# Two layer normalisations in a row, done as one and moved from VectorE to ScalarE, in the first attention of a two-layer macaron block on one Trainium2 core

## The chip, the cores and the metric

The kernel runs on one core of one Trainium2 chip. The metric is device microseconds (us) of one execution. Below, PE is TensorE, DVE is VectorE, ACT is ScalarE, POOL is GpSimd and SP is the engine whose queue issues plain DMAs. Each engine takes its instructions strictly in the order in which the program writes them, and semaphores tie the engines together.

## The reference, cut to what matters

The program is a block of six sublayers over x with 16 x 256 rows of 128 numbers. Two layers each add half a mixture-of-experts feed-forward, an attention, and half a feed-forward again. The change lies in the second sublayer and in the end of the first.

```python
def _layernorm(x, axis=-1, eps=1e-05):
    m = jnp.mean(x, axis=axis, keepdims=True)
    v = jnp.var(x, axis=axis, keepdims=True)
    return (x - m) / jnp.sqrt(v + eps)
...
x = x + 0.5 * _L0_ffn_ref(_layernorm(x, axis=-1), ...)
x = x + _L0_attn_ref(_layernorm(x, axis=-1), ...)
x = x + 0.5 * _L0_ffn_ref(_layernorm(x, axis=-1), ...)
...
def _L0_attn_ref(hidden_states, ...):
    h = _layernorm(hidden_states, gamma, beta)      # the second normalisation of the same rows
    query, keys, values = h @ Wq + bq, h @ Wk + bk, h @ Wv + bv
    query_weight = softmax((query @ Wqa + bqa) * inv_sqrt_d)
    pooled_query = cumsum(query_weight * query) / scaling
    mixed_keys = pooled_query * keys
    keys_weight = softmax((mixed_keys @ Wka + bka) * inv_sqrt_d)
    pooled_keys = cumsum(keys_weight * mixed_keys) / scaling
    return pooled_keys * values
```

The rows that enter this attention are normalised twice: once by the block, once by the attention itself, the second time with gamma and beta.

## The kernel before, in words

The 4096 rows are 8 groups of 512 rows (4 tiles of 128 rows, one row per partition). Everything stays on the chip between sublayers. The first feed-forward takes 11 chunks `k` per group: PE multiplies the group into a gate and an up product (three products each, with operands split into a high and a low part), ACT applies silu (L606), DVE multiplies twice (L1422, L1435), ACT makes the high part (L593), POOL the low part (L463, `lo = work - hi`), and PE adds the down product. Group 8 of it (`to=0` in the code) carries, between its chunks, the normalisations for groups 0 and 1 of the attention.

The attention (functions `attn0` of each engine, `step0` of POOL) takes one group `n` per step, with the second softmax of group n-1 in the same step as the first softmax of group n. In one step PE does, in this order: the query product `start_a0` (L907), the pooling of group n-1 (L1054, L1055), the keys (L910), transposes, the logits of the mixed keys of n-1 (`mixed_keys`, the first of three L1037 of a step), the logits of n (the second L1037), the values (the third L1037), the transposes of the normalised rows of group n+1 (`ahead`, L799 on `xn`), and `pool_keys` of n-1 (L1069 to L1071), which waits for softmax weights.

DVE's list of a step is written out by hand in `attn0.step`: the first of the two normalisations of group n+1 (L1235 on `x_sb`), `mix` (L1490), the statistics of the result (L1218, L1224, `ve` in L1230), the two row maxima with a scaling each (`maximum`: L1470, then L1473 on four numbers per partition), the second normalisation (L1235 on `xn`), the softmax weights of n-1 and of n (`weights`: L1478, then four L1484 each), the statistics of group n+2 (`norms_head`), and `update` (L1496, L1499).

ACT in a step copies the query and the keys with their bias, makes two high parts of expert weights for a later sublayer (L708), does the exponentials of both softmaxes (L693), copies the values and applies gamma and beta to the transposed rows (L577). POOL turns `ve` into `rstd` by a power (L439) twice per group, and makes the two low parts of the expert weights (L482, 128 x 512 each), as soon as their high parts are there.

```python
for k in (0, 1):                                    # POOL, step0
    pool.wait_ge(s_w12h, n * 2 + k + 1)
    ...
    nc.gpsimd.tensor_tensor(experts[:, one, low], experts_raw[:, one, low], experts[:, one, high].bitcast(F32),
                            ALU.subtract).then_inc(s_w12l, 1)
```

Of the kernel before, what the change touches and what calls it, by code (L numbers as in the profile page):

```python
# [27 lines left out]
TILES = 4  # L28
# [58 lines left out]
def program(nc, x_in, small_in, sel_in, w0_in, w1_in, w2_in, bias_in, ids_in, out):  # L87
# [4 lines left out]
    with ExitStack() as ctx:  # L92
# [157 lines left out]
        A0N = ("ln", "ln_of_1", "one", "two", "ve1", "rstd1", "ve2", "rstd2", "xn", "T", "hT", "q", "k", "qt", "v", "qT", "kT", "l1",  # L250
# [179 lines left out]
        def _(pool):  # L430
# [10 lines left out]
            def scale_and_shift(m, p):  # L441
                power(s_ve, s_rstd, m, p)
                pool.wait_ge(s_rstd, m + 1)
                nc.gpsimd.tensor_tensor(shift[:, p, :], minus_m[:, p, :], rstd[:, p, :], ALU.mult).then_inc(s_shift, 1)
# [5 lines left out]
            def ffn0(m, r, g, p, nxt, to):  # L450
                for k in range(N0):
# [13 lines left out]
                if to == 0:  # L465
                    power(a0["ve2"], a0["rstd2"], 1, 1)
# [81 lines left out]
        def _(act):  # L548
# [25 lines left out]

            def ahead0(n, p):
# [11 lines left out]
            def back0(m, r, g, p, nxt, to):  # L587
# [7 lines left out]
                def normed(m, g, p):  # L595
                    act.wait_ge(s_shift, m + 1)
                    for j in range(TILES):
                        last = A(xn[:, p, j:j + 1, :], tile_of(g, j), ACT.Identity, bias=shift[:, p, j:j + 1],
                                 scale=rstd[:, p, j:j + 1])
                    last.then_inc(s_xn, 1)  # L600

                kind, mn, rn, gn, pn = nxt or (None,) * 5
                for k in range(N0):
# [7 lines left out]
                    if nxt and k == 2:  # L611
                        normed(mn, gn, pn)
# [75 lines left out]
            def attn0():  # L688
# [8 lines left out]
                def step(n, p, second, norm):  # L697
# [4 lines left out]
                    if not second:  # L702
                        ahead0(n + 1, 1 - p)

# [492 lines left out]
        def _(dve):  # L1197
# [179 lines left out]
            def layer_norms(n, p):  # L1377
                yield from norms_head(n, p)
                yield
                yield from norms_rest(n, p)  # L1380

            def norms_head(n, p):
                yield from variance(norm_chain(a0, n, 5), lambda j: tile_of(n, j), p)
# [512 lines left out]
```

## Time and profile before

| what | us |
|---|---|
| median of the runs shown (3) | 1231.08 |
| lowest and highest | 1226.64, 1231.61 |
| the profiled execution's own time | 1229.75 |
| its span, first to last instruction | 1228.0 |
| DVE busy in the span | 856.2 (70%) |
| PE busy in the span | 1010.6 (82%) |
| POOL busy in the span | 644.9 (53%) |
| ACT busy in the span | 637.6 (52%) |

Times of rows are microseconds from the start of the span. A row of the timeline has the start, the busy time, the engine, the line, the operation, what is written and read, and how many instructions were merged into it; in brackets stands the idle time of the engine before it and what ended it. The first feed-forward ends and the attention begins at about 245 us; the attention's last group leaves at about 364 us.

### The profile page before, as it was taken

The page shows a single profiled execution, that of the slowest core. Times are in us where ns is not written, and L with a number is a line of the kernel's source. Part 1 is how long each engine was busy: PE and PEld are TensorE (multiplying, and loading weights), DVE is VectorE, ACT ScalarE, POOL GpSimd, SP SyncE. Part 2 cuts the span into 40 slices and gives each one's busy share as a digit, 9 for nine tenths or more (in the row PEclk, how much of TensorE's full clock was granted, in tenths as well). Part 3 has the DMA queues.
Part 4 walks back from the last instruction along what each step waited for, and adds up shares of the span by engine and source line. Part 5 has one row for each costly group of instructions (what it writes and reads, how often), then busy time and mean ns, then how long its engine had stood idle before and what let it go on. Part 6 is the DMA issues. An engine that isn't in the chain of part 4 may idle for free.

```text
span 1228.0 us, 17114 instructions
## 1 busy us (share of the span) xinstructions
PE 1010.6 (82%) x4796; PEld 795.3 (65%) x4796; DVE 856.2 (70%) x2688; ACT 637.6 (52%) x1255; POOL 644.9 (53%) x599
## 2 busy tenths in 40 slices
PE   4999999877789999999566499997388863999980
PEld 3778888656567788877344377775166652777760
DVE  6777777868967777775553477766488843777764
ACT  4656555455535655555111276665366621676763
POOL 1666666623316656665477356556116664465661
PEclk9999999989989999999555599999689975999995
DMA  9950000000000000000011566662311115567636
GB/s 334 414 228 0 0 0 0 1 1 0 1 1 1 1 1 0 0 0 1 18 51 51 204 225 236 232 235 80 107 35 34 36 40 203 202 226 250 222 112 218
DMA packets 44919, 122.80 MB, mean 100 GB/s; under 512 B 8240, under 2 KB 21168, under 8 KB 38960
## 3 DMA queue, kind: packets, MB, share of 16 engines
q1 hardware_dynamic: 34864, 101.24, 23.1%
q0 software_dynamic: 9984, 20.73, 5.3%
q8 instruction: 30, 0.49, 0.2%
q14 instruction: 41, 0.34, 0.1%
HBM read 31.25 MB, written 42.27 MB: 60 GB/s over the span
## 4 chain that ended last, share of the span: by engine, by line
PE 26%; POOL 16%; DVE 13%; issue 11%; DMA 9%; ACT 6%; DVEq 0%; POOLq 0%; ACTq 0%; SPq 0%
DMA y_rows<-ysb,to_row 8%; POOL slot_rows L498 6%; POOL y_rows L518 6%; PE bank L793 4%; PE bank L794 4%; PE bank L795 4%; PE bank L799 3%; POOL lo L463 3%; DVE lo L1776 2%; PE bank L1143 1%; DVE xn L1235 1%; DMA y_pairs<-y_rows 1%; PE bank L1134 1%; PE bank L1039 1%; DVE work L1484 1%
## 5 line engine op out<-in xcount | busy, mean ns | idle before, releaser
L463 POOL TENSOR_TENSOR lo<-work,hi 128x512 fp32r<-128x512 f32 (+1 forms) x176 | 227.3, 1291 | 179.7 <-ACT hi L593 179.7
L518 POOL DMA_INDIRECT y_rows<-ysb,to_row x184 | 187.1, 1017 | 159.2 <-DVE ysb L1745 115.4
L593 ACT ACTIVATE hi<-work 128x512 fp32r<-128x512 f32 (+1 forms) x176 | 111.0, 631 | 103.2 <-DVE work L1435 102.8
L498 POOL DMA_INDIRECT slot_rows<-row,pos x128 | 125.0, 977 | 61.6 <-issue 34.6
L1422 DVE TENSOR_TENSOR work<-work,bank 128x512 f32<-128x512 f32 (+1 forms) x176 | 120.2, 683 | 50.6 <-ACT work L606 45.7
L793 PE MATMUL bank<-xh,w_high 128*128 128x512 f32 (+1 forms) x352 | 141.3, 402 | 2.5 <-ACT work L606 1.5
L1776 DVE TENSOR_TENSOR lo<-work,hi 128x512 fp32r<-128x512 f32 x184 | 126.7, 690 | 21.5 <-ACT hi L673 18.1
L795 PE MATMUL bank<-xh,w_low 128*128 128x512 f32 (+1 forms) x352 | 139.6, 397 | 0.0
L794 PE MATMUL bank<-xl,w_high 128*128 128x512 f32 (+1 forms) x352 | 139.3, 396 | 0.0
L671 ACT ACTIVATE work<-bank,staged 128x512 f32<-128x512 f32 x184 | 129.7, 706 | 8.4 <-PE bank L795 8.1
L1435 DVE TENSOR_TENSOR work<-work,bank 128x512 f32<-128x512 f32 (+1 forms) x176 | 120.2, 683 | 11.2 <-DVE work L1422 1.1
L439 POOL TENSOR_TENSOR rstd<-ve,mhalf 128x4 f32<-128x4 f32 x56 | 58.0, 1036 | 124.3 <-DVE ve L1230 124.0
L606 ACT ACTIVATE work<-bank 128x512 f32<-128x512 f32 (+1 forms) x176 | 102.4, 592 | 30.5 <-PE bank L795 30.4
L652 ACT ACTIVATE xh<-bank 128x512 fp32r<-128x512 f32 x46 | 27.5, 598 | 138.8 <-PE bank L799 138.8
L793 PE MATMUL bank<-xh,staged 128*128 128x512 f32 x184 | 81.9, 445 | 3.2 <-DVE xl L1738 3.1
L793 PE MATMUL bank<-hi,staged 128*128 128x512 f32 x184 | 74.7, 406 | 7.1 <-DVE lo L1776 6.6
L793 PEld LDWEIGHTS bank<-xh,w_high 128*128 128x128 f32 (+1 forms) x352 | 66.3, 188 | 17.7 <-ACT work L606 2.3
L795 PEld LDWEIGHTS bank<-xh,w_low 128*128 128x128 f32 (+1 forms) x352 | 66.1, 188 | 15.9
L794 PEld LDWEIGHTS bank<-xl,w_high 128*128 128x128 f32 (+1 forms) x352 | 66.3, 188 | 14.8
L793 PE MATMUL bank<-hi,w_high 128*128 128x512 f32 (+1 forms) x176 | 71.7, 407 | 5.1 <-POOL lo L463 4.6
L794 PE MATMUL bank<-xl,staged 128*128 128x512 f32 x184 | 74.1, 403 | 0.0
L795 PE MATMUL bank<-xh,staged 128*128 128x512 f32 x184 | 74.1, 402 | 0.0
(223 smaller groups left out, 2355.1 us busy)
## 6 DMA issues: line engine op xcount, KB each, us to landing
staged<-experts SPq DMA_DIRECT2D x46, 1028.0 KB, 5.0
slot_rows<-row SPq DMA_DIRECT2D x1, 19008.0 KB, 51.3
xg<-slot_rows SPq DMA_DIRECT2D x46, 264.0 KB, 4.0
y_pairs<-y_rows SPq DMA_DIRECT2D x16, 512.0 KB, 5.1
experts_raw<-w_all SPq DMA_DIRECT2D x2, 2048.0 KB, 14.1
y_rows<-ysb,to_row POOLq DMA_INDIRECT x184, 2.4
w_raw<-w_all SPq DMA_DIRECT2D x4, 520.0 KB, 7.4
slot_rows<-row,pos POOLq DMA_INDIRECT x128, 2.3
```

Of the source, the lines that this page charges most:

```text
L463: nc.gpsimd.tensor_tensor(lo[0:M, n, :], work[0:M, 1, n, :], hi[0:M, n, :].bitcast(F32), ALU.subtract).then_inc(s_ul, 1)
L498: nc.gpsimd.indirect_dma_start(to, bass.IndirectOffsetOnAxis(pos[:, q % ROW_RING, j, k:k + 1], 0), row[:, q % ROW_RING, j, :], None).then_ ...
L518: nc.gpsimd.indirect_dma_start(y_rows[:], bass.IndirectOffsetOnAxis(to_row[:, t % 4, b:b + 1], 0), ysb[:, t % 2, b, :], None).then_inc(m_s ...
L593: A(hi[0:M, n, :], work[0:M, 1, n, :], ACT.Copy).then_inc(s_uh, 1)
L606: A(work[0:M, 0, slot0(p, k), :], GATE[(p + k) % 2][0:M, :], ACT.Silu).then_inc(s_silu, 1)
L671: A(work[:, 0, n % RING, :], RINGB[n % RING][:], ACT.Gelu, bias=b).then_inc(m_he, 1)
L793: MM(dst, w_hi, x_hi, start=start, stop=False)
L794: MM(dst, w_hi, x_lo, start=False, stop=False)
L795: return MM(dst, w_lo, x_hi, start=False, stop=stop)
L1422: V.tensor_tensor(S, S, UP[(p + k) % 2][0:M, :], ALU.mult).then_inc(s_t, 1)
L1435: V.tensor_tensor(U, S, CB2[(p + min(k, PAIRS)) % 2][0:M, :], ALU.mult).then_inc(s_u, 1)
L1776: V.tensor_tensor(l, he, h.bitcast(F32), ALU.subtract).then_inc(m_lo, 1)
```

## The change

The two normalisations become one. If v is the variance of the rows, the second normalisation sees the variance v / (v + eps), so both together are (x - m) times the power -1/2 of v + eps(v + eps), which is v(1 + eps) + eps^2. DVE now only takes the statistics and writes two rows of four numbers, `minus_m` and `ve`. POOL makes `rstd` by the power and `shift = minus_m * rstd`. ACT applies both to the rows (four activations of 128 x 128 per group, the function `normed`). The statistics of group n+2 stand now behind the two maxima and ahead of the softmax weights. POOL's two low parts of the expert weights wait for the second scaled maximum of the step (`a0["d1"]`).

```diff
+            def attn0_scale(n, p):
+                scale_and_shift(n, p, a0["ve1"], a0["rstd1"], a0["shift"])
...
                     if k == 5 and to == 0:
-                        power(a0["ve1"], a0["rstd1"], 0, 0)
-                        power(a0["ve1"], a0["rstd1"], 1, 1)
-                    if k == 10 and to == 0:
-                        power(a0["ve2"], a0["rstd2"], 0, 0)
+                        attn0_scale(0, 0)
+                        attn0_scale(1, 1)
...
-                if to == 0:
-                    power(a0["ve2"], a0["rstd2"], 1, 1)
...
             def step0(n, p, second, norm):
-                if norm and second:
-                    power(a0["ve2"], a0["rstd2"], n + 1, 1 - p)
-
+                pool.wait_ge(a0["d1"], n + 1)
                 for k in (0, 1):
...
-                        power(a0["ve1"], a0["rstd1"], n + 2, p)
+                        attn0_scale(n + 2, p)
...
+            def normed(m, g, p, shift_sem, done):
+                act.wait_ge(shift_sem, m + 1)
+                for j in range(TILES):
+                    last = A(xn[:, p, j:j + 1, :], tile_of(g, j), ACT.Identity, bias=shift[:, p, j:j + 1],
+                             scale=rstd[:, p, j:j + 1])
+                last.then_inc(done, 1)
...
+                    if to == 0 and k in (7, 8):
+                        normed(k - 7, k - 7, k - 7, a0["shift"], a0["xn"])
...
                     if not second:
                         ahead0(n + 1, 1 - p)
+                    elif norm:
+                        normed(n + 1, n + 1, 1 - p, a0["shift"], a0["xn"])
...
+            def two_norms_head(n, p):
+                yield from variance(norm_chain(a0, n, 2), lambda j: tile_of(n, j), p)
+                V.tensor_scalar(minus_m[:, p, :], mv[:, p, :, 0], -1.0, None, ALU.mult)
+                V.tensor_scalar(ve[:, p, :], mv[:, p, :, 1], 1.0 + EPS, EPS * EPS, ALU.mult, ALU.add).then_inc(a0["ve1"], 1)
...
                 def step(n, p, second, norm):
                     one, two = Chain(dve, s["one"], n * 2), Chain(dve, s["two"], (n - 1) * 4)
-                    norms = norms_rest(n + 1, 1 - p) if second and norm else iter(())
-                    some(norms, 1)
                     if second:
                         mix(n - 1, 1 - p)
-                    some(norms, 3)
-                    if second:
                         all_of(maximum(two, n - 1, 1 - p, "l2", "d2"))
                     all_of(maximum(one, n, p, "l1", "d1"))
-                    all_of(norms)
-                    if not norm:
+                    if norm:
+                        first = isinstance(n, int) and n == GROUPS - 2
+                        all_of(stats(Chain(dve, r0["chain"], GROUPS * K0C), GROUPS, 0, 0) if first else two_norms_head(n + 2, p))
+                    else:
                         norm_of(GROUPS, 0, 0)
                     if second:
                         all_of(weights(two, n - 1, 1 - p, "e2", "mixt", "w2"))
                     all_of(weights(one, n, p, "e1", "qt", "wq"))
-
-                    if norm:
-                        first = isinstance(n, int) and n == GROUPS - 2
-                        all_of(stats(Chain(dve, r0["chain"], GROUPS * K0C), GROUPS, 0, 0) if first else norms_head(n + 2, p))
-                    else:
+                    if not norm:
                         split(GROUPS, 0)
```

What this does to the order on DVE, in step n = 5 of the attention (written out, not in the loop). Before, from the maximum of group n on (`a0_l1` is PE's logits, `a0_e2` ACT's exponentials of group n-1, `st`, `mv` and `ve` the statistics):

```order
L1470 TENSOR_REDUCE mx<-bank 128x4 [waits a0_l1]
L1473 TENSOR_SCALAR mx<-mx 128x4 [waits a0_one]
L1235 TENSOR_SCALAR xn<-xn,mv,rstd 128x128 [waits a0_rstd2]
L1235 TENSOR_SCALAR xn<-xn,mv,rstd 128x128 x3
L1478 RECIPROCAL rinv<-rsum 128x4 [waits a0_e2]
L1484 SCALAR_TENSOR_TENSOR work<-work,rinv,bank 128x128 [waits a0_mixt,a0_two]
L1484 SCALAR_TENSOR_TENSOR work<-work,rinv,bank 128x128 x3
```

The same place now (L1451 and L1454 are the former L1470 and L1473, L1459 and L1465 the former L1478 and L1484):

```order
L1451 TENSOR_REDUCE mx<-bank 128x4 [waits a0_l1]
L1454 TENSOR_SCALAR mx<-mx 128x4 [waits a0_one]
L1219 BN_STATS st<-x_sb 128x6 x4
L1223 MEMSET hold 128x1 [waits a0_ln]
L1225 BN_AGGR mv<-st 128x2 x4
L1380 TENSOR_SCALAR minus_m<-mv 128x4 [waits a0_ln]
L1381 TENSOR_SCALAR ve<-mv 128x4
L1459 RECIPROCAL rinv<-rsum 128x4 [waits a0_e2]
L1465 SCALAR_TENSOR_TENSOR work<-work,rinv,bank 128x128 [waits a0_mixt,a0_two]
L1465 SCALAR_TENSOR_TENSOR work<-work,rinv,bank 128x128 x3
```

Between the maximum and the weights stood four normalising instructions; there stand now the statistics, which end with two instructions on four numbers per partition.

POOL in steps 5 and 6, before (`s_w12_high` is ACT's high part):

```order
L439 TENSOR_TENSOR rstd<-ve,mhalf 128x4 [waits a0_ve2]
L482 TENSOR_TENSOR experts<-experts_raw,experts 128x512 [waits s_w12_high] x2
L439 TENSOR_TENSOR rstd<-ve,mhalf 128x4 [waits a0_ve1]
L439 TENSOR_TENSOR rstd<-ve,mhalf 128x4 [waits a0_ve2]
L482 TENSOR_TENSOR experts<-experts_raw,experts 128x512 [waits s_w12_high] x2
```

And now, where `a0_d1` is the scaled maximum of group n:

```order
L479 TENSOR_TENSOR experts<-experts_raw,experts 128x512 [waits s_w12_high,a0_d1]
L479 TENSOR_TENSOR experts<-experts_raw,experts 128x512 [waits s_w12_high]
L439 TENSOR_TENSOR rstd<-ve,mhalf 128x4 [waits a0_ve1]
L444 TENSOR_TENSOR shift<-minus_m,rstd 128x4 [waits a0_rstd1]
L479 TENSOR_TENSOR experts<-experts_raw,experts 128x512 [waits s_w12_high,a0_d1]
```

The low parts start at the instruction that on DVE stands right ahead of the statistics; one power of each step has gone, and the power that is left stands behind the low parts and is followed by `shift`.

## Rows read from the trace of the kernel before

**Rows 1.** Busy time in the attention's six full steps: PE, PEld, DVE, ACT, POOL, clock, DMA

```profile
262.00:344.00 82.00, 64.10 (x379) 51.01 (x380) 71.09 (x268) 37.99 (x131) 27.55 (x25) 0.94 0.00 1
```

**Rows 2.** Timeline, end of the last feed-forward group and the attention's first product

```profile
237.79 0.40 PE L795 MATMUL bank<-xh,w_low 128*96 128x512 f32 x1
...
240.67 0.68 DVE L1422 TENSOR_TENSOR work<-work,bank 96x512 f32<-96x512 f32 x1
...
242.15 0.63 ACT L593 ACTIVATE hi<-work 96x512 fp32r<-96x512 f32 x1 [0.81 <-DVE work L1435]
...
242.65 1.00 POOL L439 TENSOR_TENSOR rstd<-ve,mhalf 128x4 f32<-128x4 f32 x1
243.62 1.26 POOL L463 TENSOR_TENSOR lo<-work,hi 96x512 fp32r<-96x512 f32 x1
243.68 3.31 DVE L1235 TENSOR_SCALAR xn<-xn,mv,rstd 128x128 f32<-128x128 f32 x8 [1.56 <-POOL rstd L439]
...
245.88 1.08 PE L799 MATMUL bank<-small_sb,xn 128*128 128x128 f32 x4 [1.91 <-DVE xn L1235]
...
248.04 1.93 PE L907 MATMUL bank<-xT,attn_sb 128*128 128x512 f32 x2
```

**Rows 3.** Timeline, one steady step of the attention (n = 4), PE, DVE and POOL

```profile
300.79 1.12 PE L910 MATMUL bank<-xT,attn_sb 128*128 128x512 f32 x2 [0.32 <-DVE x_sb L1499]
...
302.63 0.50 PE L1037 MATMUL bank<-brow,sel 128*128 128x512 f32 x1 [0.28 <-DVE attn L1490]
...
305.03 2.49 POOL L482 TENSOR_TENSOR experts<-experts_raw,experts  x2
...
306.35 1.20 DVE L1473 TENSOR_SCALAR mx<-mx 128x4 f32<-128x4 f32 x1
...
308.62 0.66 PE L799 MATMUL bank<-small_sb,xn 128*128 128x128 f32 x4 [1.92 <-DVE xn L1235]
308.69 1.12 DVE L1484 SCALAR_TENSOR_TENSOR work<-work,rinv,bank 128x128 f32<-128x128 f32 x4
...
309.86 0.49 PE L1069 MATMUL bank<-work,attn_sb 128*128 128x128 f32 x2 [0.59 <-DVE work L1484]
...
310.97 0.87 DVE L1218 BATCH_NORM_STATS2 st<-x_sb 128x6 f32 x4
...
312.29 0.17 DVE L1230 TENSOR_SCALAR ve<-mv 128x4 f32<-128x4 f32 x1
```

**Rows 4.** Timeline, DVE instructions on four numbers beside POOL's 128x512 subtractions

```profile
238.80 1.26 POOL L463 TENSOR_TENSOR lo<-work,hi 128x512 fp32r<-128x512 f32 x1 [0.96 <-ACT hi L593]
238.86 1.23 DVE L1230 TENSOR_SCALAR ve<-mv 128x4 f32<-128x4 f32 x1
...
253.22 2.49 POOL L482 TENSOR_TENSOR experts<-experts_raw,experts 128x512 fp32r<-128x512 f32 x2 [7.38 <-ACT experts L708]
...
254.21 0.32 DVE L1473 TENSOR_SCALAR mx<-mx 128x4 f32<-128x4 f32 x1
```

**Rows 5.** Timeline, the first logits of steps 1, 6 and 7 on PE

```profile
262.29 0.50 PE L1037 MATMUL bank<-brow,sel 128*128 128x512 f32 x1 [1.51 <-DVE attn L1490]
...
328.85 0.50 PE L1037 MATMUL bank<-brow,sel 128*128 128x512 f32 x1 [0.19 <-DVE attn L1490]
...
343.88 0.47 PE L1037 MATMUL bank<-brow,sel 128*128 128x512 f32 x1
```

**Rows 6.** Three stretches, their granted TensorE clock third from the end; columns as in rows 1

```profile
243.30:250.00 6.70, 4.79 (x12) 2.65 (x11) 3.17 (x8) 1.37 (x2) 2.54 (x3) 0.50 0.00 0
...
270.60:273.90 3.30, 3.30 (x10) 2.09 (x10) 2.95 (x14) 0.61 (x1) 1.01 (x1) 0.50 0.00 0
...
335.50:342.20 6.70, 6.12 (x19) 4.83 (x20) 4.52 (x21) 1.65 (x3) 1.69 (x2) 0.50 0.00 0
```

**Rows 7.** Timeline, four normalising instructions of one group on DVE and on ACT

```profile
195.11 1.65 ACT L598 ACTIVATE xn<-x_sb,shift,rstd 128x128 f32 x4 [0.69 <-POOL shift L444]
...
229.75 1.12 DVE L1235 TENSOR_SCALAR xn<-x_sb,mv,rstd 128x128 f32<-128x128 f32 x4 [0.16 <-POOL rstd L439]
```

More of the change, by code:

```diff
@@ L248, in program @@
         m_yb = [sem(f"m_y_loaded{b}") for b in range(Y_RING)]
-        A0N = ("ln", "ln_of_1", "one", "two", "ve1", "rstd1", "ve2", "rstd2", "xn", "T", "hT", "q", "k", "qt", "v", "qT", "kT", "l1",
+        A0N = ("ln", "ln_of_1", "one", "two", "ve1", "rstd1", "shift", "xn", "T", "hT", "q", "k", "qt", "v", "qT", "kT", "l1",
                "d1", "vc", "e1", "wq", "pool", "mixed", "l2", "mixt", "d2", "e2", "w2", "pk")
@@ L439, in power, with scale_and_shift @@
                 nc.gpsimd.tensor_tensor(rstd[:, p, :], ve[:, p, :], mhalf[:], ALU.pow).then_inc(s_done, 1)
[L441 to L444, printed above, removed]
+            def scale_and_shift(m, p, ve_sem=s_ve, rstd_sem=s_rstd, shift_sem=s_shift):
+                power(ve_sem, rstd_sem, m, p)
+                pool.wait_ge(rstd_sem, m + 1)
+                nc.gpsimd.tensor_tensor(shift[:, p, :], minus_m[:, p, :], rstd[:, p, :], ALU.mult).then_inc(shift_sem, 1)
+            def attn0_scale(n, p):
+                scale_and_shift(n, p, a0["ve1"], a0["rstd1"], a0["shift"])
             def route_exp(r):
@@ L593, in high @@
                     A(hi[0:M, n, :], work[0:M, 1, n, :], ACT.Copy).then_inc(s_uh, 1)
[L595 to L600, printed above, removed]
                 kind, mn, rn, gn, pn = nxt or (None,) * 5
@@ L1427, in back0 @@
                             some(routing, 2)
-                    if to == 0 and 6 <= k < N0 - 1:
-                        some(norms, 1)
                     dve.wait_ge(s_cb, r * (PAIRS + 1) + min(k, PAIRS) + 1)
@@ L1446, in back0 @@
                     if to == 0 and k == 0:
-                        norms = in_turns(layer_norms(0, 0), layer_norms(1, 1))
+                        norms = in_turns(two_norms_head(0, 0), two_norms_head(1, 1))
                         dve.wait_ge(s_xo, m)
                     if to == 0:
-                        some(norms, 1 if k < N0 - 1 else 2)
+                        some(norms, 2)
             def finish(m, r, g):
@@ L1502, in step @@
                     one, two = Chain(dve, s["one"], n * 2), Chain(dve, s["two"], (n - 1) * 4)
-                    norms = norms_rest(n + 1, 1 - p) if second and norm else iter(())
-                    some(norms, 1)
                     if second:
                         mix(n - 1, 1 - p)
-                    some(norms, 3)
-                    if second:
                         all_of(maximum(two, n - 1, 1 - p, "l2", "d2"))
                     all_of(maximum(one, n, p, "l1", "d1"))
-                    all_of(norms)
-                    if not norm:
+                    if norm:
+                        first = isinstance(n, int) and n == GROUPS - 2
+                        all_of(stats(Chain(dve, r0["chain"], GROUPS * K0C), GROUPS, 0, 0) if first else two_norms_head(n + 2, p))
+                    else:
                         norm_of(GROUPS, 0, 0)
```

20 lines of the change are left out of this document (1 added, 19 removed).

## The prediction

> **What bounds the kernel now.** I read the page first: its 40 slices show that DVE is busier around the first attention than PE, then the busy time by stretch, then the timeline of single steps. Only two places are touched: the end of the last feed-forward group together with the attention's start (237 to 262 us) and the attention's steps (262 to 364 us). In the six steps from 262 to 344 DVE works 71.1 of 82.0 us, PE 64.1 [rows 1]. But no engine is full, so what counts is the chain inside a step. In a steady step [rows 3] PE waits four times: 0.32 us for DVE's update, 0.28 for `mix`, 1.92 for the normalised rows of the next group, 0.59 for the softmax weights. The last two come from one piece of DVE's list: the scaled maximum L1473, an instruction on four numbers, took 1.20 us since POOL's two low parts (2.49 us from 305.03) ran beside it, then came the second normalisation, then the weights at 308.69. The start of the attention is bound differently [rows 2]: PE has nothing left, and waits 1.91 us for rows that went through POOL's last power and DVE's second normalisation.
>
> **The end of the feed-forward and step 0.** Before, DVE squeezes two groups' normalisations between the last chunks. The last up product ended at 238.2 (237.79 + 0.40), but DVE multiplied by it only at 240.67 [rows 2]. With those instructions gone I let the multiplication start at 238.3, 2.4 us earlier. From it to the start of the low part before: two multiplications of 0.68, the high part ends at 242.15 + 0.63 = 242.8, and POOL then spent until 243.62 on a power that the change has taken away. So the low part can start 2.1 us behind the multiplication, at 240.4, and end (1.26) at 241.7. PE's three down products and the query product follow: about 242.4 in place of 248.04. **Gain 5.6 us.** ACT pays for it with 2 x 1.65 us at chunks 7 and 8 [rows 7]; the same four activations stand in every other group at chunk 2, and I count 0.2 us of delay, so 5.4. PE ran at half clock there (0.50 from 243.3 to 250.0) [rows 6]; L907 took 1.93 us for two products. Fewer waits should spare most of that: 0.8. In step 0 the statistics of group 2 now stand ahead of the weights, which costs about 0.9 (the stall priced below), but the 1.51 us that PE waited for `mix` in step 1 [rows 5], because a normalisation stood in front of `mix`, goes. Entry: -5.4 - 0.8 + 0.9 - 1.5 = **-6.8 us** at the first row of rows 5, and -5.5 if the clock falls once while PE waits in step 0, which I take.
>
> **A step.** The two normalisations (2 x 1.12, rows 7), a set of statistics (about 1.5, the 1.32 us from L1218 to L1230 and 0.17 of it) and a power leave DVE and POOL. DVE falls from about 12.7 to 9 us a step, and ACT, which works 38.0 of 82 us [rows 1], takes 1.65. The Trainium skill, ScalarE: Activation LUTs, section Rules for kernel authors, says that add and multiply belong on VectorE, which is faster per element: by that rule the move loses. The rows agree on the size, 1.65 against 1.12; if it stood on the path it would cost 0.53 x 7 = 3.7 us more. It doesn't: ACT does it a whole step before PE transposes those rows.
>
> Now the chain from the maximum on, with the clock of rows 3. L1473 starts at 306.35, takes 0.17 now that POOL is idle (L1230 on the same four numbers, rows 3), and ends at 306.52. That is what POOL waits for: its low parts run from about 306.8 to 309.3 (2.49). The statistics start at 306.5 and reach `minus_m` and `ve` 1.32 us later, at 307.8, in the middle of the low parts. An instruction of that very shape, L1230, took 1.23 us when POOL's low part had started 0.06 us earlier [rows 4], and ended with it. So **the stall moves from the maximum to the statistics**: `ve` ends at about 309.35, the reciprocal follows, and the weights start at 309.5 in place of 308.69: 0.8 us later. PE then gains back its waits of 0.32 and 0.28, since `update` and `mix` have no normalisation ahead of them. Net +0.2 us a step at the same clock.
>
> The unknown term is PE's clock. PE's waits of 1.92 and 0.59 become one: the transposes of the next rows need no wait any more, PE is through at 307.4, and the weights are complete at 309.5 + 1.1, so it stands still for 3.2 us. In the last full step the same row of PE came 15.03 us after its predecessor, where the five steps ahead of it took (328.85 - 262.29) / 5 = 13.31 [rows 5]: there the clock was at half, 1.2 GHz, from 335.5 to 342.2 [rows 6], right after one more of these waits of 1.9 us. So such a fall costs 1.7 us. Of the six waits of these steps two were followed by half clock, the other one a short stretch from 270.6 to 273.9 [rows 6]; a wait of 3.2 us in one piece should bring it more often. Bounds: never (steps of 13.5, six of them 81.1, -0.5 against the 81.6 of rows 5) and always (15.2, 91.3, +9.7). I take five of six, nearer the upper end, since waits of 1.9 us sufficed twice: 81.1 + 5 x 1.7 = 89.6, **+8.0 us**.
>
> **The last step.** It has no statistics; the four normalising instructions of the next feed-forward (1.12 us undisturbed, rows 7) stand behind the maximum, now beside the two low parts. DVE gets at most one of them in between the two, so the weights behind them wait for nearly all of 2.49 us more. Bounds 0 and 2.5; I take **+2.2 us**, as every such pair in rows 3 and 4 was stalled or shifted.
>
> Sum: -5.5 + 8.0 + 2.2 = +4.7 us on the profiled execution's 1229.75, so **1234.5 us**. That execution lies 1.3 us under the median of the runs, 1231.08; its span is 1228.0. A measurement of this kernel tells about 0.5% (6.2 us) from no change, and this lies within.
>
> **The rivals.**
>
> *The clock holds.* PE waits longer but in one piece, with dense work around it, and the clock falls no oftener than before. For it: four of the six waits of 1.9 us did not lower it. Against it: two did, and the merged one is longer [rows 6]. The Trainium skill, TensorE: Matmul & The Clock Gate, section Part 1, names idleness as what lets the clock fall: read strictly, a PE that works between its waits keeps it, and by that rule this rival is the outcome. The two falls of rows 6 speak against the strict reading. Time: -6.8 - 0.5 + 2.2 = -5.1, 1224.6 us. Chance 0.22.
>
> *No stall on the statistics.* DVE's two small instructions slip in where POOL goes from the first low part to the second. For it: the L1473 at 254.21 took only 0.32, and ended between POOL's two [rows 4]. Against it: there it was one instruction, here the second, `ve`, stands behind `minus_m` and finds POOL's second part running. Then the weights start at 308.3, 0.4 us before they did, and with 0.6 gained back a step takes 12.3: six take 73.8, -7.8; with -7.7 at the entry and nothing at the end, 1214.3. If it happens in half of the steps, about 1221. Chance 0.15.
>
> *Slower.* The merged wait drops the clock in every step and PE, which has no spare wait left to hide it behind, pays more than the 1.7 us of rows 5: in the 6.7 us at half clock [rows 6] it lost up to 3.3 us of work, of which the waits of 0.32 and 0.28 hid some. At 2.7 a step takes 16.2, six 97.2, +15.6; the last step pays too, +3, and the entry -4.5: +14 at the worst, 1239 to 1243. It decides as soon as a fall costs over 2.3 us and none of the steps escapes. Chance 0.18.
>
> The forecast keeps 0.45: 1229 to 1239.
>
> **How the numbers follow.** Faster by over 0.5% is below 1224.9: the whole second rival (0.15), half of the first (0.11) and a little of the forecast's lower edge (0.04): 0.30. Slower is above 1237.2: the third (0.18) and about a fifth of the forecast (0.10): 0.28. Within 0.5%: 0.42. The range of 8 in 10 reaches from the second rival's upper half to the third's end: 1218 to 1243.
>
> **What would show it.** In the changed kernel: the first query product near 242.4; the scaled maxima at 0.17 us in every step; `minus_m` or `ve` at over a microsecond beside POOL's low parts; one PE wait of about 3 us ahead of L1069 and none ahead of the transposes; half clock in most steps; the last step's normalisation stretched from 1.1 to over 3 us. If `ve` takes 0.17 throughout, or the clock stays at 2.4 GHz, the forecast is wrong on the slow side. If the query product comes later than 245, the entry's gain was misjudged.

## The result and the profile after

The changed kernel takes 1219.64 us (median of 6 runs, 1219.00 to 1220.79) where the kernel before took 1229.94 beside it (6 runs, 1226.64 to 1234.80): a ratio of 0.9913, with a 95% interval of 0.9896 to 0.9930. It is faster by 0.9%. The forecast was 0.4% slower, 1234.5 us; the time lies in the range (1218 to 1243), by the second rival, which had a chance of 0.15.

The profiled execution's span is 1218.0 us against 1228.0. I cut both at the same instructions: the first logits of the mixed keys of step 1 and of the last step (L1037 before, L1038 after), and the last `mix` (L1490 before, L1471 after). For the kernel before, [rows 5] has the first two; its last `mix` and the three rows of the changed kernel:

```profile
353.22 0.69 DVE L1490 TENSOR_TENSOR attn<-bank,attn 128x512 f32<-128x512 f32 x1
...
255.91 0.48 PE L1038 MATMUL bank<-brow,sel 128*128 128x512 f32 x1
...
332.09 0.48 PE L1038 MATMUL bank<-brow,sel 128*128 128x512 f32 x1
...
344.85 0.69 DVE L1471 TENSOR_TENSOR attn<-bank,attn 128x512 f32<-128x512 f32 x1 [0.23 <-PE bank L1056]
```

| stretch | before | after | difference | predicted |
|---|---|---|---|---|
| start to the logits of step 1 | 262.29 | 255.91 | -6.4 | -5.5 |
| six steps | 81.59 | 76.18 | -5.4 | +8.0 |
| last step to the last `mix` | 9.34 | 12.76 | +3.4 | +2.2 |
| the rest | 874.8 | 873.2 | -1.6 | 0 |

The rest is code that the change doesn't touch. Between all the profiled executions of this study it varies from 871 to 878 us, also between kernels that are alike, so 1.6 us there mean nothing. Single times of the runs carry this too.

The timeline of the changed kernel, end of the feed-forward, to be read beside [rows 2]:

```profile
238.22 0.68 DVE L1406 TENSOR_TENSOR work<-work,bank 96x512 f32<-96x512 f32 x1 [0.26 <-PE bank L796]
...
240.81 1.26 POOL L464 TENSOR_TENSOR lo<-work,hi 96x512 fp32r<-96x512 f32 x1 [0.82 <-ACT hi L597]
240.84 0.60 PE L800 MATMUL bank<-small_sb,xn 128*128 128x128 f32 x4
...
242.91 1.02 PE L908 MATMUL bank<-xT,attn_sb 128*128 128x512 f32 x2
```

DVE now multiplies as soon as the up product is there (0.26 us idle), the last low part starts at 240.81, the transposes of the normalised rows run without a wait, and the query product starts at 242.91, at full clock (1.02 us for two products where [rows 2] had 1.93).

The timeline of the changed kernel, a steady step (n=3), to be read beside [rows 3]. Its row of POOL holds both low parts; the fence behind it is the same view of POOL alone, from 286.36 on, and shows the second one by itself:

```profile
284.60 0.17 DVE L1454 TENSOR_SCALAR mx<-mx 128x4 f32<-128x4 f32 x1
284.75 0.87 DVE L1219 BATCH_NORM_STATS2 st<-x_sb 128x6 f32 x4
285.08 2.50 POOL L479 TENSOR_TENSOR experts<-experts_raw,experts  x2 [9.60 <-DVE mx L1454]
286.07 0.30 DVE L1380 TENSOR_SCALAR minus_m<-mv 128x4 f32<-128x4 f32 x1
286.29 0.16 DVE L1381 TENSOR_SCALAR ve<-mv 128x4 f32<-128x4 f32 x1
286.56 1.12 DVE L1465 SCALAR_TENSOR_TENSOR work<-work,rinv,bank 128x128 f32<-128x128 f32 x4
287.73 0.49 PE L1070 MATMUL bank<-work,attn_sb 128*128 128x128 f32 x2 [2.34 <-DVE work L1465]
```

```profile
286.30 1.27 POOL L479 TENSOR_TENSOR experts<-experts_raw,experts  x1
```

The maximum takes 0.17 us, as forecast. `minus_m` starts 0.99 us after POOL's first low part and takes 0.30 us, 0.13 more than alone: it is held until that part ends. `ve` is recorded from 286.29, a hundredth of a microsecond ahead of POOL's second part, and takes 0.16. The stall that the forecast rests on is not there, in no step: the view of the tile `ve` gives all eight of this line (six in the attention, and two at the end of the feed-forward) as

```profile
L1381 DVE TENSOR_SCALAR ve<-mv x8: 155/159/164, 224.2 to 311.0; 128x4 f32<-128x4 f32 x8
```

with the shortest, the median and the longest in ns. So the weights start 1.96 us after the scaled maximum started (2.34 before, [rows 3]), and PE has one wait of 2.3 us in place of 1.9 and 0.6.

The timeline of the changed kernel, last step:

```profile
335.79 0.17 DVE L1454 TENSOR_SCALAR mx<-mx 128x4 f32<-128x4 f32 x1
335.87 3.02 DVE L1236 TENSOR_SCALAR xn<-x_sb,mv,rstd 128x128 f32<-128x128 f32 x4
336.04 2.51 POOL L479 TENSOR_TENSOR experts<-experts_raw,experts 128x512 fp32r<-128x512 f32 x2 [9.37 <-DVE mx L1454]
...
339.01 1.12 DVE L1465 SCALAR_TENSOR_TENSOR work<-work,rinv,bank 128x128 f32<-128x128 f32 x4
339.04 0.63 PE L800 MATMUL bank<-small_sb,xn 128*128 128x128 f32 x4 [2.89 <-DVE xn L1236]
```

Here the stall is as forecast: four instructions take 3.02 us in place of 1.12 [rows 7].

The granted clock of the changed kernel, by stretch (busy time of each engine, then the clock; the last columns are DMA):

```profile
275.40:278.80 3.40, 3.40 (x11) 2.19 (x10) 1.57 (x3) 0.61 (x1) 0.08 (x1) 0.50 0.00 0
289.00:292.40 3.40, 3.40 (x11) 2.19 (x10) 1.38 (x2) 0.69 (x1) 0.00 (x0) 0.51 0.00 0
312.90:316.30 3.40, 3.40 (x13) 2.61 (x12) 1.90 (x6) 0.02 (x1) 0.59 (x2) 0.51 0.00 0
326.60:330.00 3.40, 3.40 (x11) 2.19 (x10) 1.56 (x3) 0.62 (x1) 0.07 (x1) 0.50 0.00 0
340.20:343.60 3.40, 3.40 (x14) 3.31 (x15) 2.14 (x7) 0.58 (x2) 0.00 (x0) 0.51 0.00 0
```

Four of the six steps contain a stretch at 1.2 GHz (the first four rows), each behind the wait of 2.1 to 2.3 us; the two others have the same wait, of 2.3 us, and no such stretch. From `mix` to `mix` the four take 13.1 to 13.4 us, 13.24 in the mean, the two others 11.6 and 11.9, 11.74 in the mean: a fall costs 1.5 us, where the forecast had 1.7. The fifth row lies in the last step.

### The profile page after: what moved, and what is told of

The parts are those of the page before. It is cut to its first block, busy times and chain, and to the rows that moved or that the text cites. A ratio compares the mean times of both kernels' runs of the same rounds, so it can differ in the third digit from the quotient of the medians.

```text
span 1218.0 us, 17008 instructions
## 1 busy us (share of the span) xinstructions
PE 1006.4 (83%) x4796; PEld 794.2 (65%) x4796; DVE 823.1 (68%) x2552; ACT 648.5 (53%) x1287; POOL 637.3 (52%) x599
## 4 chain that ended last, share of the span: by engine, by line
PE 43%; POOL 16%; DVE 12%; issue 11%; DMA 10%; ACT 7%; POOLq 0%; DVEq 0%; SPq 0%; ACTq 0%
PE bank L794 9%; PE bank L796 8%; PE bank L795 8%; DMA y_rows<-ysb,to_row 8%; POOL slot_rows L495 6%; POOL y_rows L515 6%; PE bank L800 4%; POOL lo L464 4%; PE bank L857 2%; DVE lo L1751 2%; DMA y_pairs<-y_rows 1%; PE bank L1040 1%; PE bank L1135 1%; PE bank L1144 1%; DVE ysb L1720 1%
## 5 line engine op out<-in xcount | busy, mean ns | idle before, releaser
L1751 DVE TENSOR_TENSOR lo<-work,hi 128x512 fp32r<-128x512 f32 x184 | 126.8, 691 | 21.2 <-ACT hi L672 17.6
L439 POOL TENSOR_TENSOR rstd<-ve,mhalf 128x4 f32<-128x4 f32 x48 | 49.6, 1034 | 68.8 <-DVE ve L1231 68.5
```

The lines of the kernel that those rows point to most:

```text
L1751: V.tensor_tensor(l, he, h.bitcast(F32), ALU.subtract).then_inc(m_lo, 1)
```

## The experiments

Theory: the gain is the entry (-6.4) and steps (-5.4) in which the statistics slip past POOL, less the last step; had `ve` been held, the forecast would have come true. The rivals: POOL's wait is what helps; the engine that normalises is what helps; POOL's low parts hold up nothing of weight. Each kernel was compared with the kernel before on the same chip, and chips differ from experiment to experiment: where two experiments are set side by side, the ratios count.

### 1. No wait on POOL

```diff
-                pool.wait_ge(a0["d1"], n + 1)
```

> The changed kernel without POOL's wait for the second scaled maximum; all else stays. Theory A (the wait and the merged normalisation work together: the scaled maximum runs clear of the low parts, and the two small instructions of the statistics pass between POOL's two low parts): without the wait POOL starts some 1.3 us ahead of the scaled maximum, as in rows 3 of before, the maximum takes about 1.2 us again in place of 0.17, and the weights start about 0.7 to 1.0 us later in each of seven steps: +5 to +7 us; the last step, whose normalisation then finds POOL nearly done, gives back about 2: 1222.5 to 1225. Rival B (the wait does nothing; all of the gain is work taken from DVE): 1219.6 within 2 us, the weights where they are. Rival C (the wait only delays POOL and costs time): 1215 to 1217.

Measured: 1218.09 us, ratio 0.9894 (0.9864 to 0.9924), which can't be told from the change itself. Rival B's time holds and theory A missed. Timeline of this kernel, step n=3:

```profile
283.23 2.49 POOL L478 TENSOR_TENSOR experts<-experts_raw,experts  x2 [9.21 <-ACT experts L708]
284.12 0.40 DVE L1453 TENSOR_SCALAR mx<-mx 128x4 f32<-128x4 f32 x1
...
285.75 0.17 DVE L1379 TENSOR_SCALAR minus_m<-mv 128x4 f32<-128x4 f32 x1
285.83 0.17 DVE L1380 TENSOR_SCALAR ve<-mv 128x4 f32<-128x4 f32 x1
...
286.11 1.12 DVE L1464 SCALAR_TENSOR_TENSOR work<-work,rinv,bank 128x128 f32<-128x128 f32 x4
```

POOL waits for ACT's high parts, and ACT now normalises ahead of them, so POOL starts 0.89 us ahead of the maximum and not 1.32 [rows 3]. The maximum loses 0.23, the statistics come when POOL is through, and the weights start 1.99 us after the maximum in place of 1.96. In these steps the wait trades one small stall for another. That the times agree is the sum of two terms, though: the six steps take 78.25 us from `mix` to `mix` (76.42 in the change), five of them with a stretch at half clock, and the last one, where the normalisation takes 1.11 us, 10.29 in place of 13.71.

### 2. The wait alone, in the kernel before

```diff
+                pool.wait_ge(a0["d1"], n + 1)
                 for k in (0, 1):
                     pool.wait_ge(s_w12h, n * 2 + k + 1)
```

> The kernel before with POOL's wait for the second scaled maximum and nothing else of the change. Theory A: the maximum falls from 1.2 to 0.17 us, but the four normalising instructions (128 x 128 each) that stand behind it are now beside the low parts and take about 3.0 us in place of 1.1, so the weights start about 0.9 us later in six steps and 2 in the last: +6 to +8, 1236 to 1238 against 1229.9. Rival B (the wait does nothing): 1229.9 within 2 us. Rival D (the wait is worth the microsecond of the maximum by itself): -6, 1224.

Measured: 1239.96 us, ratio 1.0071 (1.0045 to 1.0097): theory A, a little beyond its span. Timeline, step n=4:

```profile
310.22 0.17 DVE L1474 TENSOR_SCALAR mx<-mx 128x4 f32<-128x4 f32 x1
310.30 3.03 DVE L1236 TENSOR_SCALAR xn<-xn,mv,rstd 128x128 f32<-128x128 f32 x4
310.69 2.55 POOL L483 TENSOR_TENSOR experts<-experts_raw,experts  x2 [1.76 <-DVE mx L1474]
```

The same wait that does nothing in the change costs 0.7% where four large instructions stand behind the maximum.

### 3. The entry alone

The kernel before, with groups 0 and 1 as in the change (their statistics, `attn0_scale` and ACT's `normed` at chunks 7 and 8), the steps as before:

```diff
-                        norms = in_turns(layer_norms(0, 0), layer_norms(1, 1))
+                        norms = in_turns(two_norms_head(0, 0), two_norms_head(1, 1))
...
+                    if to == 0 and k in (7, 8):
+                        normed(k - 7, k - 7, k - 7, a0["shift"], a0["xn"])
```

> The kernel before, with the merged normalisation only for groups 0 and 1 at the end of the feed-forward (statistics on DVE, applied by ACT at chunks 7 and 8); groups 2 to 7 are normalised twice as before, and POOL waits for nothing new. Theory A (the entry's term of the prediction, 5.5 to 6.8 us, stands by itself and the steps are untouched): the first query product near 243, the first product L1490 some 6.8 us earlier, its seven successors in 91.7 us as before: 1229.9 - 6.8 = 1223. Rival B (the end of the feed-forward is bound elsewhere, what is won there is waited for later): 1227 to 1230.

Measured: 1222.12 us, ratio 0.9942 (0.9924 to 0.9960): theory A. Timeline: the query product and the first `mix`, which [rows 2] and the kernel before have at 248.04 and 261.56:

```profile
242.96 1.02 PE L908 MATMUL bank<-xT,attn_sb 128*128 128x512 f32 x2
...
255.45 0.68 DVE L1488 TENSOR_TENSOR attn<-bank,attn 128x512 f32<-128x512 f32 x1
```

Two groups of eight bring 0.4 to 0.8% of the 0.9%. In the trace the entry is 6.1 us. The steps were not quite as before: the seven from the first `mix` take 89.5 us, where the kernel before has 91.7, since the long stretch at half clock of its last full step [rows 6] is missing; shorter ones stand in three other steps. In the change, the last step gives back 3.4 of the 5.4 us that the six steps win.

### 4. The merged normalisation on DVE

The same is done for groups 0 and 1, between the chunks 7 and 8 of the feed-forward; that part of the edit is left out here.

```diff
                     elif norm:
-                        normed(n + 1, n + 1, 1 - p, a0["shift"], a0["xn"])
...
+            def two_norms_rest(n, p):
+                dve.wait_ge(a0["shift"], n + 1)
+                normed(lambda j: tile_of(n, j), p).then_inc(a0["xn"], 1)
...
+                    if second and norm:
+                        two_norms_rest(n + 1, 1 - p)
                     if second:
                         mix(n - 1, 1 - p)
```

> The changed kernel, but the merged normalisation is applied by DVE (four instructions per group, (x - mean) x rstd, at the start of a step and between the chunks 7 and 8 of the last feed-forward group), not by ACT. Theory A (the gain comes from DVE's list getting shorter): 2 x 1.12 us back on DVE in the feed-forward's end, of which 1 to 2 reach the query product, and 1.1 us ahead of the product L1471 in each step, of which 0.3 to 1.0 reach PE: +3 to +7, 1222.5 to 1226.5. Rival E (the merging alone is what helps, the engine makes no difference): 1219.6 within 2. Rival F (the instructions are cheaper on DVE, 1.12 against 1.65 us, so the move to ACT costs): 1215 to 1218.

Measured: 1224.14 us, ratio 0.9953 (0.9927 to 0.9979), in the span of theory A, but its intervals meet those of the change, and the trace shows less: the first `mix` comes at 255.79 (254.73 in the change), the seven steps from it take 90.25 us (90.12). So DVE's 1.1 us ahead of `mix` are not seen in the sum of the steps (the two without a fall take 12.25 and 11.83 us, where the change has 11.90 and 11.57), and only about one microsecond at the entry is; the other 3.3 us of this execution's difference to the change lie behind the attention, in code that is the same. By the trace, most of the gain is the merging, not the engine.

### 5. The last step

```diff
+                if norm:
+                    pool.wait_ge(a0["d1"], n + 1)
+                else:
+                    pool.wait_ge(s_xn, GROUPS + 1)
-                pool.wait_ge(a0["d1"], n + 1)
```

> The changed kernel, but in the last step, which has no statistics, POOL waits for the end of DVE's normalisation of the next feed-forward's rows in place of the scaled maximum. Theory A (the low parts hold up that normalisation, 3.0 us in place of 1.1): it takes 1.1 again, the weights start 1.3 us after the scaled maximum in place of 3.2, the attention ends 1.9 us earlier, up to 3.4 if the clock's fall in that step goes too: 1216 to 1217.7. Rival B (something else sets the end of the last step, so the wait only moves): 1219.6 within 1 us.

Measured: 1216.57 us, ratio 0.9898 (0.9878 to 0.9918), 3.1 us under the change's median: theory A. The interval meets that of the change (0.9896 to 0.9930), so the trace has to carry it: the normalisation takes 1.10 us, the last step 10.29 in place of 13.71 (`mix` to `mix`), at full clock throughout.

### 6. Five small instructions

```diff
-                V.tensor_scalar(minus_m[:, p, :], mv[:, p, :, 0], -1.0, None, ALU.mult)
+                for j in range(TILES):
+                    V.tensor_scalar(minus_m[:, p, j:j + 1], mv[:, p, j, 0:1], -1.0, None, ALU.mult)
```

> The changed kernel with minus_m written by four instructions on one number per partition in place of one on four, so that five small instructions and not two stand behind the statistics when POOL's first low part is running. Theory A1 (at the change from POOL's first to its second instruction only about two instructions of DVE get in, as two of the four 128 x 128 ones did in the last step): the third waits for the end of POOL's second, ve ends about 1.2 us later, the weights follow, +1.2 in six steps and one or two more falls of the clock: 1226 to 1230. Rival A2 (all small ones that wait get in, one behind the other, and POOL's second starts later): +0.45 us in six steps, 1221 to 1223. Rival A3 (nothing is blocked, the 0.30 of minus_m is chance): 1219.6 to 1221.

Measured: 1224.61 us, ratio 0.9953 (0.9932 to 0.9975), between the theories, and the trace shows why: both happen in one execution. Timelines of DVE and of POOL, steps n=1 and n=4:

```profile
259.62 0.34 DVE L1381 TENSOR_SCALAR minus_m<-mv 128x1 f32<-128x1 f32 x4
259.88 0.16 DVE L1382 TENSOR_SCALAR ve<-mv 128x4 f32<-128x4 f32 x1
...
296.40 0.34 DVE L1381 TENSOR_SCALAR minus_m<-mv 128x1 f32<-128x1 f32 x4
296.66 1.26 DVE L1382 TENSOR_SCALAR ve<-mv 128x4 f32<-128x4 f32 x1
```

```profile
259.86 1.31 POOL L479 TENSOR_TENSOR experts<-experts_raw,experts  x1
...
296.62 1.27 POOL L479 TENSOR_TENSOR experts<-experts_raw,experts  x1
```

The rows are those of POOL's second part. A `ve` recorded 0.02 us after it gets through (in step n=2 one at 0.03), one recorded 0.04 us after it is held to its end. Three of the six `ve` beside POOL took 0.16, the others 1.12 to 1.26; two of those came 0.17 to 0.18 us into POOL's second part. And the four on one number per partition were not held at all, though POOL's first part was running.

### 7. The stall forced

```diff
-                V.tensor_scalar(minus_m[:, p, :], mv[:, p, :, 0], -1.0, None, ALU.mult)
+                for j in range(TILES):
+                    V.tensor_scalar(minus_m[:, p, j:j + 1], mv[:, p, j, 0:1], -1.0, None, ALU.mult)
+                for j in range(TILES):
+                    V.tensor_scalar(mx[:, 4 + p, j:j + 1], mv[:, p, j, 0:1], -1.0, None, ALU.mult)
```

> The changed kernel with what the prediction took for granted: eight small instructions (the four columns of minus_m, and four of the same into an unused tile) stand between the statistics and ve, so that ve comes when POOL's second low part is running. Theory P (a stall of ve costs what the prediction said, the weights start about 3.1 us after the scaled maximum in place of 1.95, and the clock falls in nearly all steps): a step without a fall goes from 11.65 to 12.8 us and one with a fall from 13.2 to 14.4; six falls in place of four: +8 to +11, 1227.5 to 1231. Rival H (PE has slack, the wait is hidden): 1219 to 1222.

Measured: 1232.21 us, ratio 1.0013 (0.9996 to 1.0031): theory P, and a little beyond. Timelines of DVE and POOL in step n=3:

```profile
291.79 0.34 DVE L1381 TENSOR_SCALAR minus_m<-mv 128x1 f32<-128x1 f32 x4
292.04 0.33 DVE L1383 TENSOR_SCALAR mx<-mv 128x1 f32<-128x1 f32 x4
292.28 1.02 DVE L1384 TENSOR_SCALAR ve<-mv 128x4 f32<-128x4 f32 x1
...
293.42 1.12 DVE L1468 SCALAR_TENSOR_TENSOR work<-work,rinv,bank 128x128 f32<-128x128 f32 x4
```

```profile
292.02 1.26 POOL L479 TENSOR_TENSOR experts<-experts_raw,experts  x1
```

The weights start 3.1 us after the maximum, PE waits 3.5 us, and all six steps hold a stretch at half clock, two of them one of 6.8 us. From the first `mix` (253.67) to the seventh (343.07) are 89.4 us; the forecast had 89.6 for six steps. The stall is in five of the six: the statistics of the sixth are those of the next feed-forward, which the edit leaves as they are, and that step takes 13.1 us as in the change.

### 8. The same, with the stall avoided

The edit is against experiment 7.

```diff
-                V.tensor_scalar(ve[:, p, :], mv[:, p, :, 1], 1.0 + EPS, EPS * EPS, ALU.mult, ALU.add).then_inc(a0["ve1"], 1)
+                for j in range(TILES):
+                    last = V.tensor_scalar(ve[:, p, j:j + 1], mv[:, p, j, 1:2], 1.0 + EPS, EPS * EPS, ALU.mult, ALU.add)
+                last.then_inc(a0["ve1"], 1)
```

> The kernel of the forced stall (eight one-number instructions ahead of ve), with ve itself written as four instructions on one number per partition. In the forced stall the one-number instructions took 0.33 us for four while POOL's second low part ran, and ve on four numbers 1.02. Theory A (an instruction on one number per partition is not held up by POOL, so ve in four parts runs through in the middle of the second low part): the four parts take about 0.35 us together, the weights start some 2.5 us after the scaled maximum in place of 3.1, PE's wait is 2.9 in place of 3.5, the clock still falls in four to six steps: 1223 to 1228 against 1232. Rival B (ve is held up in whatever form it comes, what passed were instructions that came at the change of POOL's instructions): the first part takes 0.8 or more, weights at 3.1 or later, 1231 to 1235.

Measured: 1225.11 us, ratio 0.9956 (0.9935 to 0.9976): theory A. Three instructions more, and by the ratios 0.6% or 7 us less, because none of the twelve is held, as the timeline of step n=3 shows:

```profile
287.19 0.34 DVE L1381 TENSOR_SCALAR minus_m<-mv 128x1 f32<-128x1 f32 x4
287.44 0.32 DVE L1383 TENSOR_SCALAR mx<-mv 128x1 f32<-128x1 f32 x4
287.68 0.32 DVE L1385 TENSOR_SCALAR ve<-mv 128x1 f32<-128x1 f32 x4
```

### 9. The statistics behind the weights

```diff
                     all_of(maximum(one, n, p, "l1", "d1"))
-                    if norm:
-                        first = isinstance(n, int) and n == GROUPS - 2
-                        all_of(stats(...) if first else two_norms_head(n + 2, p))
-                    else:
+                    if not norm:
                         norm_of(GROUPS, 0, 0)
...
                     all_of(weights(one, n, p, "e1", "qt", "wq"))
+                    if norm:
+                        first = isinstance(n, int) and n == GROUPS - 2
+                        all_of(stats(...) if first else two_norms_head(n + 2, p))
```

> The changed kernel with the statistics of group n+2 behind the softmax weights, where they stood before, not ahead of them; POOL's wait stays. Theory A (what PE waits for ahead of the last product of a step is DVE's list from the maximum to the weights): the weights start 1.3 us after the scaled maximum in place of 1.95, PE's wait there falls from 2.3 to about 1.7 us, and half to all of 0.65 us comes out in each of seven steps, with as many falls of the clock or fewer: 1213 to 1218. Rival B (the statistics only move in front of the update and the next product, PE waits there instead): 1219 to 1221.

Measured: 1212.91 us, ratio 0.9861 (0.9839 to 0.9883): theory A, just past the better end of its span. The waits of PE in the six steps (total, times, longest), here and in the change, and the clock here:

```profile
PE bank L1070 <- DVE work L1465: 8.6, 6, 1.4
PE bank L911 <- DVE x_sb L1480: 2.5, 5, 0.5
```

```profile
PE bank L1070 <- DVE work L1465: 13.6, 6, 2.3
```

```profile
245.00:344.00 99.00, 78.27 (x521) 65.00 (x519) 67.89 (x240) 61.64 (x202) 30.55 (x31) 1.00 0.00 1
```

PE's wait for the weights falls by 0.8 us a step, half of which comes back as a wait for the update, and the clock does not fall once. The steps take 11.1 to 11.9 us. The weights start 1.04 us after the maximum, not 1.3: DVE has time to wait 0.65 us for ACT's exponentials.

### 10. The statistics at the very end

The same move, but behind the update, and with experiment 5.

> The changed kernel with the statistics at the very end of a step, behind the weights and behind the update, and with POOL's wait in the last step on the normalisation. Theory A: the weights start 1.3 us after the scaled maximum, the update is not held up, and the last step is 1.9 to 3.4 us shorter: 0.6 x 6 + 1.9 and more, 1211 to 1215. Rival B (the statistics now stand in front of the product of the next step): 1216 to 1219.

Measured: 1211.91 us, ratio 0.9860 (0.9838 to 0.9882): near the better end of theory A's span, and no better than experiment 9, which lacks the last step's gain. Both happened: the update is no longer late, but the statistics stand in front of `mix`, and PE waits for it, 2.9 us in five steps.

### 11. and 12. Experiment 9 with the last step, and without POOL's wait

Experiment 9 with the edit of experiment 5:

> Statistics behind the weights and, in the last step, POOL's wait on the normalisation: the two edits that each helped, together. Theory A (they act in different steps and add up): steps of 11.1 to 11.9 us as with the first alone, the last one 10.3 in place of 12.6: 1212.9 - 2.3 = 1210.6, within 1.5. Rival B (the low parts, now later in the last step, hold up what follows): 1213 to 1214.

Measured: 1209.85 us, ratio 0.9834 (0.9816 to 0.9851): theory A. The interval meets that of experiment 9, but the trace shows the gains add up: the six steps take 68.6 us there and 68.7 here, the last one 12.6 and 10.7. And experiment 9 with the edit of experiment 1:

> Statistics behind the weights and POOL without its wait for the scaled maximum. Theory A (the wait is worth the few tenths that the scaled maximum loses beside the low parts, and costs 1.9 us in the last step): the maximum takes 0.41 us in place of 0.17, the weights start 1.3 us after it in place of 1.05, seven steps lose at most 0.24 each, the last one gains 2.3: 1211 to 1213. Rival B (with nothing else in the way the stalled maximum lets the clock fall again): 1216 to 1222. Rival C (POOL's early start is worth more than it costs): under 1210.5.

Measured: 1208.23 us, ratio 0.9823 (0.9805 to 0.9842), in the span of rival C, which the interval doesn't tell from theory A, nor the kernel from the one before. The maximum loses up to 0.23 us, but the weights start 1.05 us after it all the same, since ACT's exponentials set that. The wait can go. These two beat both kernels, by 1.7 and 1.8% of the kernel before.

## Why the prediction was wrong

**The entry was right.** The query product was put near 242.4 and came at 242.91; the stretch gained 6.4 us where 5.5 to 6.8 were given. The clock fell once in step 0, as taken (3.4 us at half clock from 251.5); the stall of 0.9 us that was counted there did not come. Experiment 3 shows that this part stands by itself.

**The step that failed** is "the stall moves from the maximum to the statistics": "`ve` ends at about 309.35, ... 0.8 us later". The arrival was right: `minus_m` comes 1.3 us after the maximum, inside the low parts. What was wrong is where inside. POOL starts 0.48 us after the maximum's start, its second part begins 1.22 later, and `minus_m` comes 0.23 us ahead of that and is held for 0.13. The forecast let `ve`, as the second instruction, find POOL's second part running; in the trace it is recorded 0.01 us ahead of that part (over the six steps, from 0.02 ahead to level with it), and gets through. I had the row that shows it [rows 4] and gave it a chance of 0.15, since I took two instructions to be one too many. A margin of a few hundredths of a microsecond can't be read from rows of another step; it called for a higher chance, not for a verdict. That the time came out near the 1221 us which the rival gave for half of the steps is luck: the stall was missing in every step, for which the rival had 1214.3, and the falls of the clock and the last step, which it did not count, brought the rest.

**What hung on it** fell with it: the wait of 3.2 us was 2.3, the falls were four and not five, and the six steps gained 5.4 us where they were to lose 8.0. Experiment 7 puts the failed step back in place, and its seven extra small instructions hide ahead of the held `ve`: 1232.2 us and 89.4 us for six steps, where the forecast said 1234.5 and 89.6; experiment 8, with the same instructions and no stall, takes 81.3, the change 76.4. So it is the late `ve` that separates the forecast from the measurement. That the two sums meet within 0.2 us is in part luck: the five steps with the stall take 14.3 to 17.6 us, where the forecast had 15.2 for one with a fall, and the sixth 13.1.

**A second term was too small.** The forecast gave 0.6 us a step back from `update` and `mix`, the two waits of PE in [rows 3]. In a step without a fall (n=4, the kernel before and the changed one; [rows 3] has the start of the weights before, 308.69) the time from the start of the weights to the next `mix` falls from 6.45 to 4.98 us, about 1.5:

```profile
315.14 0.68 DVE L1490 TENSOR_TENSOR attn<-bank,attn 128x512 f32<-128x512 f32 x1
...
299.88 1.12 DVE L1465 SCALAR_TENSOR_TENSOR work<-work,rinv,bank 128x128 f32<-128x128 f32 x4
...
304.86 0.69 DVE L1471 TENSOR_TENSOR attn<-bank,attn 128x512 f32<-128x512 f32 x1 [0.56 <-PE bank L1056]
```

So the steps without a fall take 11.7 us and not the 12.3 of the second rival. And DVE's load was put at 12.7 us a step; by [rows 1] it is 71.1 of 82.0, or 11.5 in a step of 13.31. Nothing hangs on that figure.

**The last step** was right in kind, a stall of four instructions from 1.1 to 3.0 us, and its size too small, +3.4 where +2.2 was given: the clock fell there as well, which the term did not hold. Experiment 5 takes both back.

**POOL's wait** was taken to be what frees the maximum. It does, but experiment 1 shows that the change has weakened that stall already by another way, ACT's order, which I did not follow past ACT's own time: four activations ahead of the high parts make POOL later, by 0.4 us against the maximum. Of a step that is moved to an engine, what stands behind it there moves too.

**The clock.** The forecast took longer single waits to mean more falls. In the counts this holds roughly, with one profiled execution of each kernel; PE's waits in a step, and the steps of the six that have a stretch at 1.2 GHz:

| kernel | PE's waits in a step | steps with half clock |
|---|---|---|
| experiments 9, 11, 12 | 1.4 and 0.5 | 0 |
| experiment 10 | 1.4 to 1.8 and 0.3 to 0.8 | 0 |
| before | 1.7 to 1.9 and 0.6 | 2, one of them twice as long |
| experiment 3 (steps as before) | 1.7 to 1.9 and 0.6 | 3 |
| after, experiments 4 and 5 | 2.1 to 2.4 | 4 |
| experiment 1 | 2.2 to 2.4 | 5 |
| experiment 6 | 2.4 in three, then 3.5, 3.3 and 2.1 | 4, one of them twice as long |
| experiment 2 | 2.8 and 0.2 to 0.6 | 5, one of them twice as long |
| experiment 8 | 2.7 to 2.8, once 2.1 | 6 |
| experiment 7 | 3.3 to 3.5, once 2.1 | 6, two of them twice as long |

In experiments 10 and 12 a stretch that began ahead of the six steps reaches one to two microseconds into the first. Single steps don't follow the table: in experiment 2 a step with a wait of 2.8 us kept its clock, in experiment 6 one with 2.1 lost it. What decides for a single step stays open.

The rule that the prediction weighed (the Trainium skill, TensorE: Matmul & The Clock Gate, section Part 1: idleness lets the clock fall) agrees with the order of these rows, but not in the strict reading that the prediction tried: work between the waits did not keep the clock in the change. The other rule (the Trainium skill, ScalarE: Activation LUTs, section Rules for kernel authors: add and multiply belong on VectorE) gave nothing here: with DVE in ACT's place (experiment 4) the kernel was no faster.

What stays open: how far `ve` in the change can move before it is held. Experiment 6 brackets it between 0.03 and 0.04 us after POOL's recorded start, on the records' own accuracy.

## What to carry to other kernels

When a stall between two engines moves, look at what is next in line on both sides at the new place, and at how near their edges lie: within a tenth of a microsecond both outcomes deserve a chance, and a version that keeps the two apart (here the statistics behind the weights, 0.5% more) is worth more than either. Ask of each wait of the tensor engine whether its clock survives it: here 0.8 us less in each step also spared four falls at 1.5 us each. And when work goes to another engine, follow what that engine does behind it: the low parts came later for that reason, and the wait that was added for the purpose was not needed.

## What was unexpected of the hardware

DVE's instructions on one number per partition were not held up by POOL, in any row: four took 0.32 to 0.34 us whether POOL was idle or in the middle of a low part (experiments 6 to 8), while the same operation on four numbers took 0.16 free and 0.9 to 1.26 held, and four on 128 numbers 1.1 free and 3.0 held. Writing twelve small ones for nine (experiments 8 and 7) made the six steps 8.1 us shorter in the traces. The Trainium skill, SBUF — State Buffer, section Who interferes with whom, says that a VectorE instruction with at most one SBUF input, outside the two-port modes, does not contend with GpSimd, and that against one in a two-port mode whoever issues first has the shared port pair for the whole instruction. The held rows agree with the second: they end with POOL's instruction. The rows on one number would fit the first, but no run here shows which mode an instruction took. And that a `ve` recorded up to 0.03 us behind POOL's start still gets through shows that the recorded start alone doesn't tell who was first.
